# Last attended rows split ahead of the placing, one late subtraction after the last gate, part of the biases loaded earlier

## The diff under test

`norm` is cut into `moments` (statistics) and the rest. For tile 11 ScalarE rounds the attended rows of tile 13 ahead of the deviation instead of behind it, and VectorE makes their lo part ahead of the normalization and of the placing of tile 10 instead of behind both. VectorE's subtraction for expert 3 moves from behind `find_rows` to between the last `gate` and the last `put`. Four insertion points in TensorE's last outputs move by a few matmuls. The biases of experts 5 to 7 are loaded at step 3 of the output stage, and only those of experts 0 to 4 where all eight were loaded.

```diff
@@ -106,6 +106,7 @@
 LATE_RING, LO_PIECES, POOL_LATE = 4, 4, 3
 XRING, X1_RAW, X1_RING, BEHIND, LAG = 3, 6, 9, 5, 3
 CONSTS = 24
+BIAS_LATE = 2 * EARLY_W
 ROUND = 1.5 * 2.0 ** 23
 HALF_ROW = 63.5
 
@@ -939,13 +940,17 @@
     dve.tensor_tensor(x1[:, s], g["po"][s][:], g["x"][:, s], ALU.add).then_inc(g["x1_done"], 1)
 
 
-def norm(dve, g, t):
-
-    s, x1, xn = t % 2, g["x1"], normed_rows(g, t)
+def moments(dve, g, t):
+
     dve.wait_ge(g["x1_done"], t + 1)
-    dve.bn_stats(g["stats"][:], x1[:, s]).then_inc(g["stats_done"], 1)
+    dve.bn_stats(g["stats"][:], g["x1"][:, t % 2]).then_inc(g["stats_done"], 1)
     wait_apart(dve, g["stats_done"], t + 1, g["waited"])
     dve.bn_aggr(g["mv"][:], g["stats"][:]).then_inc(g["aggregated"], 1)
+
+
+def norm(dve, g, t):
+
+    s, x1, xn = t % 2, g["x1"], normed_rows(g, t)
     dve.wait_ge(g["std_done"], t + 1)
     dve.reciprocal(g["rstd"][:], g["std"][:]).then_inc(g["rstd_done"], 1)
     dve.wait_ge(g["rstd_done"], t + 1)
@@ -1121,6 +1126,11 @@
                         store_rows(sp, g, scratch, t - 1)
                     if t == 0:
                         store_att(sp, stream, scratch, B - 1, home)
+                    if t == 3:
+
+                        sp.wait_ge(stream["att_stored"], START + B * 16)
+                        sp.dma_start(g["area"][:, BIAS_LATE:E * D],
+                                     io["be"][:, BIAS_LATE:].broadcast_to([P, E * D - BIAS_LATE])).then_inc(g["bias_loaded"], 16)
                     if t in EXPERT_AT:
                         load_expert(EXPERT_AT.index(t))
                     if t == OT - 2:
@@ -1133,7 +1143,7 @@
                         load_late(sp, g, io, LATE_RING - 1)
 
                         sp.wait_ge(g["e_lo"], E)
-                        sp.dma_start(g["area"][:, 0:E * D], io["be"].broadcast_to([P, E * D])).then_inc(g["bias_loaded"], 16)
+                        sp.dma_start(g["area"][:, 0:BIAS_LATE], io["be"][:, 0:BIAS_LATE].broadcast_to([P, BIAS_LATE])).then_inc(g["bias_loaded"], 16)
                     if t + 2 < OT:
                         sp.wait_ge(x1_done, t + 1)
                         load_x(t + 2)
@@ -1223,10 +1233,13 @@
                 act.sem_inc(a_hi, 1)
                 split(1)
                 act.wait_ge(consts, CONSTS)
-                for t in range(OS):
+                for t in range(OS - 1):
                     deviation(act, g, t)
                     split(t + 2)
                     turn(t)
+                split(OS + 1)
+                deviation(act, g, OS - 1)
+                turn(OS - 1)
                 for e in range(E):
                     split_late_hi(act, g, e)
 
@@ -1314,8 +1327,9 @@
                 split(1)
                 dve.wait_ge(consts, CONSTS)
                 dve.wait_ge(small_loaded, 32)
-                for t in range(OS):
+                for t in range(OS - 1):
                     add_rows(dve, g, t)
+                    moments(dve, g, t)
                     norm(dve, g, t)
                     if t > 0:
                         put(t - 1)
@@ -1323,11 +1337,19 @@
                     if t == 1:
                         prepare()
                     gate(t)
-                put(OS - 1)
+                t = OS - 1
+                add_rows(dve, g, t)
+                moments(dve, g, t)
+                split(t + 2)
+                norm(dve, g, t)
+                put(t - 1)
+                gate(t)
+                split_late_lo(dve, g, POOL_LATE)
+                put(t)
                 find_tiles()
                 read_table()
                 find_rows()
-                for e in range(POOL_LATE, E):
+                for e in range(POOL_LATE + 1, E):
                     split_late_lo(dve, g, e)
 
             @block.tensor
@@ -1406,19 +1428,19 @@
                             mm.then_inc(o_done, 1)
                         if i == n // 6:
                             rank(OS - 2)
-                        if i == n // 2:
+                        if i == n // 2 + 3:
                             turn(OS - 1)
-                        if i == 3 * n // 4:
+                        if i == n // 2 + 8:
                             logits(pe, g, OS - 1)
                         if i == n - 3:
                             tabulate(OS - 2)
-                        if i == n + 2:
+                        if i == n + 3:
                             rank(OS - 1)
                         if i == n + 9:
                             count()
                         if i == n + 15:
                             tabulate(OS - 1)
-                        if i == n + 24:
+                        if i == n + 26:
                             turn_ids()
 
                 pe.wait_ge(stream["first_lo"], 1)
@@ -1620,9 +1642,10 @@
                 lo(0)
                 lo(1)
                 for t in range(OS, OT):
+                    moments(dve, g, t)
                     norm(dve, g, t)
                 dve.wait_ge(g["expert_ready"], 1)
-                dve.wait_ge(g["bias_loaded"], 16)
+                dve.wait_ge(g["bias_loaded"], 32)
                 for j in range(NT):
                     e = dve.value_load(expert_i[0:1, j:j + 1], min_val=0, max_val=E - 1)
                     if j > 0:
```

More of the change, by code:

```diff
@@ L939, in add_rows @@
     dve.tensor_tensor(x1[:, s], g["po"][s][:], g["x"][:, s], ALU.add).then_inc(g["x1_done"], 1)
+def moments(dve, g, t):
+    dve.wait_ge(g["x1_done"], t + 1)
+    dve.bn_stats(g["stats"][:], g["x1"][:, t % 2]).then_inc(g["stats_done"], 1)
+    wait_apart(dve, g["stats_done"], t + 1, g["waited"])
+    dve.bn_aggr(g["mv"][:], g["stats"][:]).then_inc(g["aggregated"], 1)
 def norm(dve, g, t):
     s, x1, xn = t % 2, g["x1"], normed_rows(g, t)
-    dve.wait_ge(g["x1_done"], t + 1)
-    dve.bn_stats(g["stats"][:], x1[:, s]).then_inc(g["stats_done"], 1)
-    wait_apart(dve, g["stats_done"], t + 1, g["waited"])
-    dve.bn_aggr(g["mv"][:], g["stats"][:]).then_inc(g["aggregated"], 1)
     dve.wait_ge(g["std_done"], t + 1)
```

## What the kernel has to compute

```python
def reference(x, ctx, Wq, Wk, Wv, Wo, W_gate, b_gate, W_e, b_e):
    # x (32, 56, 512), ctx (32, 1500, 512), 16 query heads, 4 key/value heads, head size 96
    x = x + attention(layernorm(x), ctx, Wq, Wk, Wv, Wo)      # keys and values from ctx and the rows of x
    xn = layernorm(x)
    logits = xn @ W_gate + b_gate                             # 8 experts
    _, top_idx = top_k(logits, 2)
    y_all = relu(einsum('bsd,edh->bseh', xn, W_e) + b_e)
    return x + take_along_axis(y_all, top_idx[..., None], axis=2).mean(axis=2)
```

## Where the time went without the edit

| what | value |
|---|---|
| time, median of 3 runs | 3366.41 us (3365.94 to 3369.28) |
| the profiled execution: time, span | 3365.83 us, 3364.1 us |
| busy share of the span: TensorE, VectorE, ScalarE, GpSimd | 99%, 59%, 49%, 29% |
| chain of waits: TensorE in the expert products, L1675 (ps_o, ps_e) | 20.4%, 10.1% |
| TensorE busy, 3150 to 3200 us | 45.16 of 50 us |
| TensorE busy, 3200 to 3250 us | 42.88 of 50 us |
| TensorE busy, 3250 to 3300 us | 50.00 of 50 us |
| from issue to landing, transfers of `raw`, 3172 to 3204 us | 2.2 / 4.0 / 5.2 us (least, median, most) |
| landing of the one bias load, 2048 KB | 8.3 us |

### Profiler output for the unedited kernel

One profiled execution on the slowest core, in us unless ns is written; L12 is line 12 of the kernel. 1 busy time (PEld: TensorE's weight loads), 2 busy tenths in 40 slices (PEclk: granted clock), 3 DMA queues, 4 the chain that ended last, 5 costly groups with the idle time before them and its releaser, 6 DMA issues. The chain is left out here.

```text
span 3364.1 us, 64582 instructions
## 1 busy us (share of the span) xinstructions
PE 3326.3 (99%) x21634; PEld 3105.6 (92%) x21634; DVE 1994.0 (59%) x3089; ACT 1646.5 (49%) x3146; POOL 980.3 (29%) x852
## 2 busy tenths in 40 slices
PE   8999999999999999999999999999999999999989
PEld 8989999999999999999999999999999999997877
DVE  5346555555566666665666655555556666667745
ACT  3225555555555555555555555555555555553232
POOL 0042222222222222222222222222222222225354
PEclk9999999999999999999999999999999999999999
DMA  6542222222212222222222222222221222225655
GB/s 231 198 145 60 60 65 65 65 61 61 58 50 59 59 64 65 64 64 65 65 61 64 59 60 65 65 65 61 61 58 50 58 60 64 65 67 174 211 180 188
DMA packets 306512, 282.86 MB, mean 84 GB/s; under 512 B 199840, under 2 KB 256544, under 8 KB 306336
## 3 DMA queue, kind: packets, MB, share of 16 engines
q1 hardware_dynamic: 301504, 265.99, 26.9%
q0 software_dynamic: 4960, 16.26, 1.5%
HBM read 208.28 MB, written 73.89 MB: 84 GB/s over the span
## 5 line engine op out<-in xcount | busy, mean ns | idle before, releaser
L835 PE MATMUL ps_proj<-wv_hi,parts 128*125 128x384 f32 x3072 | 875.6, 338 | 0.0
L780 DVE TENSOR_TENSOR probs_lo<-probs,probs_hi 125x448 fp32r<-125x448 f32 (+1 forms) x896 | 609.5, 687 | 340.9 <-ACT probs_hi L706 330.4
L822 PE MATMUL ps_proj<-parts,wk_hi 128*128 128x500 f32 x2304 | 709.8, 389 | 2.9 <-DVEq L734 2.9
L150 POOL TENSOR_SCALAR parts<-raw 128x1000 fp32r<-128x1000 f32 (+1 forms) x198 | 217.0, 1096 | 1684.0 <-PE ps_proj L835 771.9
L835 PEld LDWEIGHTS ps_proj<-wv_hi,parts 128*125 128x125 f32 x3072 | 559.9, 185 | 4.7
L835 PE MATMUL ps_proj<-wv_lo,parts 128*125 128x384 f32 x1536 | 518.1, 337 | 0.0
L698 ACT ACTIVATE probs<-ps_scores 125x448 f32<-125x448 f32 (+1 forms) x896 | 462.2, 516 | 110.9 <-PE ps_scores L883 63.2
L822 PEld LDWEIGHTS ps_proj<-parts,wk_hi 128*128 128x128 f32 x2304 | 430.6, 188 | 90.4 <-DVEq L734 3.2
L685 ACT CAST values_hi<-ps_proj 125x384 fp32r<-125x384 f32 x384 | 184.0, 479 | 645.4 <-PE ps_proj L835 645.4
L706 ACT CAST probs_hi<-probs 125x448 fp32r<-125x448 f32 (+1 forms) x896 | 484.1, 540 | 28.4
L748 DVE TENSOR_TENSOR values_lo<-ps_proj,values_hi 125x384 fp32r<-125x384 f32 x384 | 214.0, 557 | 426.6 <-ACT values_hi L685 423.8
(11 more groups left out here) (233 smaller groups left out, 5524.1 us busy)
## 6 DMA issues: line engine op xcount, KB each, us to landing
raw<-in_ctx SPq DMA_DIRECT2D x192, 500.0 KB, 3.6
qk_hi<-proj_out_hi SPq DMA_DIRECT2D x60, 224.0 KB, 2.0
qk_lo<-proj_out_lo SPq DMA_DIRECT2D x60, 224.0 KB, 2.4
queries_hi<-qk_hi SPq DMA_DIRECT2D x32, 336.0 KB, 3.5
queries_lo<-qk_lo SPq DMA_DIRECT2D x32, 336.0 KB, 3.6
att_raw<-attended SPq DMA_DIRECT2D x128, 84.0 KB
probs<-att_raw SPq DMA_DIRECT2D x31, 336.0 KB, 5.7
probs<-inverse_sums SPq DMA_DIRECT2D x31, 336.0 KB, 3.1
```

The costliest lines, as they stand in the source:

```text
L780: dve.tensor_tensor(prs[1][0:R, u % PRING, 0:N], pr[0:R, u % PRING, 0:N], f(prs[0][0:R, u % PRING, 0:N]), ALU.subtract).then_inc(p_lo, 1)
L822: mm = pe.matmul(pproj[n % 2][:, 0:CS], w["wk"][a][:, j // 3, i * P:(i + 1) * P], ct[v][:, c, j // 3, :], start=(j == 0), stop=(j == 3 * K ...
L835: mm = pe.matmul(pproj[n % 2][0:VT, 0:KD], ct[a][:, t // VTC, j // 3, s], w["wv"][v][:, j // 3, :], start=(j == 0), stop=(j == 3 * KT - 1))
```

## Expected

It took the expert stage's start, set by VectorE's index through the gathers, as the bound. Logits about 4 us earlier, partly lost to the moved subtraction, left 1.5 to 2 us: 3364.4 us, range 3361.8 to 3367.0.

## On the chip

New time over old: 1.0014, so close to no change.

The changed kernel takes 3372.45 us (median of 20 runs, 3369.86 to 3377.11), the kernel before 3367.05 us (20 runs, 3365.94 to 3369.6). The ratio is 1.0014, with a 95% interval of 1.0007 to 1.0020: 5.4 us slower, where 3364.4 us was forecast.

What follows compares the result with a forecast made beforehand.

Steps and rivals of the forecast that it cites:

- The expert stage runs without a gap: Expert stage: TensorE's throughout, so the change can only move its start, before at 3205.97 us after 8.61 us idle.
- The start follows the index by way of the gathers: Ahead of the expert stage: GpSimd's third gather ends last, at 3202.50; gathers need VectorE's index, ready at 3195.27.
- The early split takes away TensorE's wait of 2.17 us: TensorE's last outputs: no wait for the lo part, some ten matmuls gain about 0.2 us each, logits about 4 us earlier.
- The moved subtraction waits for the fourth late load: Ahead of the last placing: load issued about 3180.3, placing starts near 3186.7 instead of 3188.75, index 1.5 to 2 us earlier.
- The bias load split in two moves bytes that nobody waits for.: Output stage loads: splitting the bias load was claimed to move only bytes without a waiting consumer; no size given.
- The subtraction taken from the end was hidden behind GpSimd.: Behind the index: VectorE's subtraction removed there was claimed to be hidden behind GpSimd; no size given.
- The strongest way to a slower kernel: Stage's end: fourth load late, TensorE stalls, clock halves for ten matmuls (2 us), index 1 us later, 3367.4 us.

Runs made afterwards that it cites:

- early split alone: The changed kernel with the bias load whole and late again and VectorE's subtraction for expert 3 back behind the index: 3365.33 us, ratio 0.9991.

## Looking back

### Why the prediction was wrong

The main cause of the slower kernel is the early load of three experts' biases, which the prediction dismissed. It is issued directly ahead of an expert's weights. Counted from the tile's deviation (ScalarE's one step in the normalization of each tile), GpSimd starts to round these weights 1.59 us later. Its rounding and subtraction then slow VectorE's normalization and placing, and VectorE comes to its picking of experts 1.25 us late and on top of GpSimd's next subtraction: two operations of 0.36 us together take 1.74. TensorE then waits 1.64 us for the rank, and its granted clock is 0.58 from 3109 to 3113 us. From the deviation of tile 3 to that of tile 11 the stage takes 84.92 us instead of 80.75. With the biases loaded whole and late again that stretch is 80.74 us, and the kernel goes from 5.4 us over the kernel before to 0.8; with the two issues only swapped it is 80.74 us too; with the load two steps later, 81.08 us; with the early load put alone into the kernel before, 84.47 us.

The second cause, of nearly the same size, is VectorE's subtraction for expert 3, moved ahead of the last placing. From tile 11's deviation to the index (the row numbers by which GpSimd gathers) it took 19.62, 22.31, 19.78 and 22.74 us in the four kernels that have it there, and 17.57 and 17.13 us in the two that keep the early split and have the subtraction behind the index; the kernel before took 19.76. With that subtraction alone put back behind the index the changed kernel went from 5.4 us over the kernel before to 1.6. So the subtraction took back the whole gain of the early split, and the bias load came on top.

Step by step:

- The expert stage runs without a gap, so only the moment of its start counts. Right: from its first transpose to the end it takes 158.1 us in both traces (3364.1 - 3205.97 and 3370.8 - 3212.71).
- The start follows the index by way of the gathers. Right in both traces, 10.88 and 10.67 us behind it.
- The early split takes away TensorE's wait of 2.17 us and its slow matmuls, and tile 11's logits come about 4 us earlier. Right: counted from tile 11's deviation, VectorE takes them up after 5.91 us instead of 10.13, 4.22 us earlier. With this split alone the index comes 2.63 us earlier than before, and the kernel takes 3365.33 us against 3368.41.
- The moved subtraction waits for the fourth late load and takes back a part: the placing was to start about 2 us earlier, the index 1.5 to 2. The mechanism was right and the size was off, which makes this the second step that failed: the placing started 12.37 us behind the deviation instead of 13.42 (1.05 earlier), the index 19.62 instead of 19.76 (0.14 earlier), and in the three other kernels with this order the index was 0.02, 2.55 and 2.98 us later than before. The load was issued 5.11 us behind the deviation, as forecast, but landed 5.2 us after its issue where some 4 were taken, and the subtraction took 1.24 us instead of 0.95. (The forecast's own terms, 3180.3, 4, 0.83 and 0.95, add up to 3186.1 and not to the 3186.7 that it states.) VectorE stood idle for 3.62 us ahead of the subtraction. The rest of the index's delay went to the placing's small operations, up to 0.53 us each beside GpSimd, and to TensorE's waits of 2.15 and 1.10 us. With the subtraction put back behind the index the whole stretch is 17.57 us.
- "The bias load split in two moves bytes that nobody waits for." This is the first step that failed. Nobody waits for the biases; but the bytes stood in the same queue ahead of bytes that set when GpSimd works, and VectorE's chain had no room for that work where it then fell. The prediction costed a transfer by its own consumer only.
- "The subtraction taken from the end was hidden behind GpSimd." It gained nothing: from the index to the expert stage 10.67 us instead of 10.88, as four subtractions still ran in one piece behind the index (3.54 us, 3.55 before) and the first gather took 3.79 us beside them (3.78 before).
- The strongest way to a slower kernel was placed at the end of the stage, with a halved clock and 3367.4 us. It does exist: with the biases whole and late again, and with the bias load behind the weights, the clock was at 0.50 after the waits and the index came 22.31 and 22.74 us behind the deviation, 2.55 and 2.98 us later than before and not 1. In the changed kernel's trace the clock stayed at 1.00 there. The loss that the clock took part in lay near 3109 us.

By the medians, against the kernel before: early split alone, -3.1 us, with an interval that reaches 1.0000; with the moved subtraction, +0.8; with the early bias load as well, +5.4. The subtraction is thus worth 3.9 us (3.8 with the early load present) and the early bias load 4.6 (4.7 without the subtraction); put alone into the kernel before, the early load gave +2.3 us. Each carries about 3 us of uncertainty, so the medians can't rank the two causes. That the early load is the larger part of what stands against the kernel before rests on the changed kernel's trace: the stretch up to tile 11's deviation is 4.17 us longer there, and the one from that deviation to the expert stage 0.35 us shorter. TensorE's moved insertion points were in every kernel that has the early split and were never moved alone, so their part is not known. That the subtraction's cost varies from run to run with the clock is argued from four traces and not counted over many.

### What to carry to other kernels

Before a load is moved to a place where "the queue is free", look at what is issued right behind it, which engine starts when that lands, and what it then shares with the engine on the critical chain. When two engines slow each other, the time at which an uncritical one works is a part of the schedule. Work moved ahead of a critical step has to have its data ready there, or the critical step inherits its wait.

### What the runs showed of the hardware

A gather's issue on GpSimd takes longer when it meets an unbroken run of VectorE's subtractions. In the changed kernel:

```profile
3202.33 3.54 DVE L1036 TENSOR_TENSOR parts<-raw,parts 128x768 fp32r<-128x768 f32 x4
```

```profile
3203.14 3.79 POOL L1459 DMA_INDIRECT gathered_rows<-xn_rows,index  x1 [5.59 <-DVE index L1322]
```

The gather ends at 3206.93, 1.06 us behind the end of the run at 3205.87, and gathers with VectorE idle take 0.95 us. Seven of the eight traces show 3.78 or 3.79 us for it; in the eighth, where VectorE paused for 0.49 us in between, it took 1.18 us and the expert stage began 8.37 us behind the index instead of 10.7 to 11.2. In two kernels, the early bias load alone and the subtraction put back, the second gather met a single subtraction of 0.96 us and took 1.62 and 1.70 us. The Trainium skill, "SBUF — State Buffer", section "SBUF: two separate sides", tells of descriptors that GpSimd can't write while VectorE runs an instruction in a two-port mode. The subtractions here have two inputs in SBUF, and for those the same section has VectorE hold the shared ports, for the whole of an instruction, only against a GpSimd operation that reads SBUF. The traces agree that the gather waits, and show a wait for the whole run of four; which part of the gather waited is not shown. No run here changed the run of subtractions alone, so the gain of 2.5 us is seen and not tested.

A stall of like length halved TensorE's clock in some places and not in others. Near tile 5 the granted clock fell after 1.64 us (the changed kernel, 0.58 in the 4 us behind) and after 1.84 us (the early bias load alone, 0.59), and did not after 1.83 us (the subtraction put back, 1.00); between tiles 3 and 5 that was 3.45 and 3.72 us lost against 2.30. At the end of the stage it did not fall after 2.15 and 1.10 us (the changed kernel) nor after 2.68 and 0.74 us (the bias load at step 5), and fell to 0.50 after 2.79 and 0.97 us (the bias load behind the weights) and after 3.67 us (the biases whole and late). From tile 11's deviation to the index those four took 19.62 and 19.78 us against 22.74 and 22.31. A stall of TensorE of 2 to 4 us there therefore cost either its own length or up to about 3 us more.
